# The overlap of node and edge work rebuilt in a graph-network layer: index rows by TensorE, a PSUM bank per kind, 24 last quads over 12 steps, two lists

**Profiler page.** How to read it: one execution, slowest core, us unless ns; L and a number is a source line. 1 busy time by engine, 2 the same in 40 slices (tenths; PEclk the granted TensorE clock), 3 DMA queues, 4 the chain that set the end, 5 groups by cost and what they waited for, 6 DMA issues and landing times.

```text
span 768.2 us, 13389 instructions
## 1 busy us (share of the span) xinstructions
PE 592.6 (77%) x3803; PEld 450.5 (59%) x3803; DVE 599.6 (78%) x2563; ACT 496.9 (65%) x1191; POOL 615.7 (80%) x607
## 2 busy tenths in 40 slices
PE   2999999999999998888797879999877777200210
PEld 2878788787878877656565657787544444200210
DVE  7999999999999999988876888888889886300400
ACT  4999999999999998877767545443567675000000
POOL 4788888888888877688788788878788888888884
PEclk9999999999999999998989969999999999555565
DMA  8699999999999988878868877657688897443332
GB/s 311 228 340 348 337 327 358 335 346 336 342 342 337 338 324 310 317 269 228 193 143 185 209 143 155 132 114 133 137 190 183 181 202 134 53 36 35 35 35 20
DMA packets 87416, 167.51 MB, mean 218 GB/s; under 512 B 10519, under 2 KB 61900, under 8 KB 75694
## 3 DMA queue, kind: packets, MB, share of 16 engines
q1 hardware_dynamic: 52062, 140.53, 53.2%
q0 software_dynamic: 35280, 26.11, 24.0%
HBM read 88.94 MB, written 77.66 MB: 217 GB/s over the span
## 4 chain that ended last, share of the span: by engine, by line
PE 50%; DVE 20%; POOL 13%; issue 7%; ACT 7%; DMA 3%; SPq 0%; POOLq 0%; DVEq 0%; PEldq 0%; ACTq 0%
PE ps L561 16%; POOL out_dram L463 11%; PE ps L548 9%; DVE stat L903 5%; DVE xs L898 5%; PE ps L592 5%; PE ps L599 5%; ACT hne L740 5%; PE ps L552 4%; PE ps L624 4%; PE ps L586 3%; PE ps L579 2%; DVE eqs L919 2%; ACT hn L723 2%; PE ps L626 1%
## 5 line engine op out<-in xcount | busy, mean ns | idle before, releaser
L463 POOL DMA_INDIRECT out_dram<-xdst,src_i x196 | 315.5, 1610 | 71.2 <-issue 48.7
L723 ACT ACTIVATE hn<-xs,chain 128x128 f32<-128x128 f32 x588 | 250.2, 486 | 1.5 <-DVE chain L881 1.5
L442 POOL DMA_INDIRECT xdst<-x_dram,dst_i x196 | 193.6, 988 | 35.4 <-issue 33.9
L561 PE MATMUL ps<-lw_sb,hT 128*128 128x128 f32 x1568 | 215.8, 282 | 0.0
L561 PEld LDWEIGHTS ps<-lw_sb,hT 128*128 128x128 f32 x1568 | 195.0, 196 | 2.8
L903 DVE BATCH_NORM_STATS2 stat<-xs 128x6 f32<-128x128 f32 x784 | 177.4, 273 | 1.6 <-DMA xs<-x_dram 1.6
L548 PE MATMUL ps<-ident,hn 128*128 128x128 f32 x784 | 128.2, 287 | 36.4 <-POOL hn L437 13.0
L898 DVE TENSOR_TENSOR xs<-ps,xs 128x512 f32<-128x512 f32 x196 | 133.6, 682 | 20.3 <-PE ps L561 11.7
L548 PEld LDWEIGHTS ps<-ident,hn 128*128 128x128 f32 x784 | 86.3, 143 | 83.7 <-issue 59.7
L437 POOL TENSOR_SCALAR hn<-xs,chain 128x128 f32<-128x128 f32 x196 | 103.4, 528 | 32.3 <-DVE chain L881 26.4
L919 DVE SCALAR_TENSOR_TENSOR eqs<-rows,src_f,before 128x384 bf16<-128x384 int32 x196 | 116.4, 609 | 2.4 <-DMA rows<-src_win_dram 2.4
(11 more groups left out here) (151 smaller groups left out, 547.2 us busy)
## 6 DMA issues: line engine op xcount, KB each, us to landing
xs<-x_dram SPq DMA_DIRECT2D x48, 1024.0 KB, 8.1
out_dram<-xs SPq DMA_DIRECT2D x43, 1024.0 KB, 5.2
rows<-src_win_dram SPq DMA_DIRECT2D x49, 384.0 KB, 4.2
y_dram<-xdst SPq DMA_DIRECT2D x49, 256.0 KB, 3.8
out_dram<-xs SPq DMA_DIRECT2D x12, 512.0 KB, 3.4
attr<-attr_t_dram SPq DMA_DIRECT2D x49, 100.0 KB
xdst<-x_dram,dst_i POOLq DMA_INDIRECT x196, 6.5
out_dram<-xdst,src_i POOLq DMA_INDIRECT x196, 3.7
```

The source lines that it names most:

```text
L442: nc.gpsimd.indirect_dma_start(xdst[:, t, :], None, x, bass.IndirectOffsetOnAxis(ap=dst_i[:, t:t + 1], axis=0)).then_inc(gathered[t // BAT ...
L463: nc.gpsimd.indirect_dma_start(out, bass.IndirectOffsetOnAxis(ap=sidx[:, t:t + 1], axis=0), xdst[:, t, :], None, compute_op=ALU.add).then_ ...
L561: last = nc.tensor.matmul(ps[:, bank, k * P:(k + 1) * P], hT[:, q, k * P:(k + 1) * P], lw_sb[:, :], start=(not odd and k == 0), stop=(odd ...
L723: last = nc.scalar.activation(hn[:, q, k, :], xs[:, s, t, :], ACT.Identity, bias=chain[:, s, 7, t:t + 1], scale=chain[:, s, 6, t:t + 1])
```

**Timings so far.**

- median of three runs (lowest, highest): 765.4 us (763.81, 766.9)
- profiled execution: its own time: 770.07 us
- its span, mean granted TensorE clock: 768.2 us, 0.897

**Reference program.**

```python
h = jnp.maximum(_layernorm(x, axis=-1), 0.0)               # x: 100000 nodes x 128
W = jax.nn.relu(edge_attr @ mlp_w1 + mlp_b1) @ mlp_w2 + mlp_b2   # edge_attr: 25000 edges x 50
messages = W * h[dst]
agg = jax.ops.segment_sum(messages, src, num_segments=h.shape[0])
return x + ((h + agg) @ lin_w + lin_b)
```

**Change tried.** The 24 last quads are spread over edge steps -1 to 10 as 4, 4, 4, 2, 0, 2, 2, 0, 2, 2, 0, 2. GpSimd norms five tiles in 16 instead of four up to quad 184 and none after, spreads the gathers over these 184 quads, and then only scatters. The row of sources comes from TensorE (eight transposes of a broadcast column per edge step, in two halves) instead of a DMA. PSUM banks, which rotated through two rings of four, are given out by kind. Two lists instead of four, of the first 40 tiles. The statistics of edge rows are finished per two groups instead of four. ScalarE copies the result rows of an edge step out one step earlier, and a batch is always stored whole.

```diff
-POOL_NORM = 1
-SHARED = 12
-LISTS = 4
-CHUNKS = 3
-EDGE_LAG = 2
+POOL_NORM = (1, 1, 1, 2)
+STEP_QUADS = (4, 4, 4, 2, 0, 2, 2, 0, 2, 2, 0, 2)
+LISTS = 2
+CHUNKS = 4
...
+    SHARED = next(g for g in range(NG) if stored_by(g, QA) == NB)
+    POOL_QUADS = QA + sum(STEP_QUADS[:3])
+    def t_bank(n):
+        return n % QUADS if n < QA else n % 2
+    def l_bank(n):
+        return QUADS + (n % QUADS if n < QA else n % 2)
+    Z_BANK, E_BANK, W_BANK, C_BANK, R_BANK, M_BANK = 2, 3, 6, 7, 4, 5
+    def pool_norms(n):
+        return POOL_NORM[n % QUADS] if n < POOL_QUADS else 0
...
 # GpSimd
-            for n in range(QA):
-                norm(n + 2)
-                for t in range(n * beside // QA, (n + 1) * beside // QA):
+            for n in range(POOL_QUADS):
+                if n + 2 < POOL_QUADS:
+                    norm(n + 2)
+                for t in range(n * ET // POOL_QUADS, (n + 1) * ET // POOL_QUADS):
                     gather(t)
-            norm(QA + 2)
-            for j in range(SHARED):
...
-            for t in range((SHARED - EDGE_LAG) * QUAD, ET):
+            for t in range(ET):
                 if t == ET - 4 * QUAD:
                     fetch_list()
                 scatter(t)
 # TensorE
+            def rows(g, h):
+                if g or h:
+                    pe.wait_ge(compared, 2 * g + h)
...
+                for k in range(QUAD):
+                    t = g * QUAD + 2 * h + k
+                    last = nc.tensor.transpose(ps[:, C_BANK, k * P:(k + 1) * P], src_w[:, t:t + 1].to_broadcast([P, P]),
+                                               ident[:, :])
+                last.then_inc(rows_ready, 1)
...
+            for j in range(-1, NG + 1):
+                quads = step_quads(j, QA)
+                for n in quads[0:1]:
+                    node_step(n)
                 if j + 1 < NG:
                     z(j + 1)
                     turn_edges(j + 1)
+                for n in quads[1:2]:
+                    node_step(n)
+                if j >= 1:
+                    e_lin(j - 1)
+                if j + 1 < NG:
+                    rows(j + 1, 0)
+                if 0 <= j < NG:
+                    w(j)
+                for n in quads[2:]:
+                    node_step(n)
+                if j + 1 < NG:
+                    rows(j + 1, 1)
 # VectorE
+            def compare(g, h):
+                dve.wait_ge(rows_ready, 2 * g + h + 1)
+                for k in range(2):
+                    t = g * QUAD + 2 * h + k
+                    ins = nc.vector.scalar_tensor_tensor(
+                        out=eqs[:, 2 * h + k, :], in0=ps[:, C_BANK, k * P:(k + IN_FLIGHT) * P], scalar=src_f[:, t:t + 1],
+                        in1=before[:, (TILES - IN_FLIGHT) * P:], op0=ALU.is_equal, op1=ALU.mult,
+                        accum_out=clash[:, t:t + 1])
+                ins.then_inc(compared, 1)
```

More of the change, by code:

```diff
@@ L43, in edge_tiles, with step_quads, stored_by, list_at @@
     return -(-edges // (P * QUAD)) * QUAD
[L46 to L93, removed]
+def step_quads(j, QA):
+    first = QA + sum(STEP_QUADS[:j + 1])
+    return range(first, first + (STEP_QUADS[j + 1] if j + 1 < len(STEP_QUADS) else 0))
+def stored_by(g, QA):
+    return (QA + sum(STEP_QUADS[:g + 2])) // QUADS
+def list_at(j, early):
+    m, chunk = divmod(j - early - 4, CHUNKS)
     return (m, chunk) if 0 <= m < LISTS else (None, None)
-def list_tiles(NB, NBA):
+def list_tiles(NB, QA, early):
     first, mean, var, spans = [], 0.0, 0.0, []
-    for t in range(SHARED * QUAD):
-        share = 1.0 - (NBA + t // (2 * QUAD)) / NB
+    for t in range(early * QUAD):
+        share = 1.0 - stored_by(t // QUAD, QA) / NB
         low = mean - 5 * math.sqrt(var)
@@ L117, in build, with before_last @@
     DUMP = x.shape[0]
-    QA = NQ - 2 * SHARED
+    QA = NQ - sum(STEP_QUADS)
     NBA = QA // QUADS
+    SHARED = next(g for g in range(NG) if stored_by(g, QA) == NB)
     EARLY = SHARED * QUAD
     TILES = LISTS + 1
[L122 to L133, removed]
+    NP = -(-NG // 2)
+    POOL_QUADS = QA + sum(STEP_QUADS[:3])
+    assert QA % QUADS == 0 and NBA > 40 and SHARED + 4 + CHUNKS * LISTS < NG and TILES >= IN_FLIGHT
+    assert all(n % 2 == 0 for n in STEP_QUADS)
+    spans = list_tiles(NB, QA, SHARED)
+    def t_bank(n):
[3 more added lines that the diff above has]
+    Z_BANK, E_BANK, W_BANK, C_BANK, R_BANK, M_BANK = 2, 3, 6, 7, 4, 5
+    def before_last(n, bank_of):
+        return max((m for m in range(max(0, n - QUADS), n) if bank_of(m) == bank_of(n)), default=None)
+    def pool_norms(n):
+        return POOL_NORM[n % QUADS] if n < POOL_QUADS else 0
     with ExitStack() as ctx:
@@ L262, in build @@
         e_hn = sem("e_hn")
+        z_done = sem("z_done")
+        z_relu = sem("z_relu")
+        e_turned = sem("e_turned")
+        e_relu = sem("e_relu")
+        rows_ready = sem("rows_ready")
+        compared = sem("compared")
+        w_done = sem("w_done")
+        msg_ready = sem("msg_ready")
+        y_done = sem("y_done")
+        y_ready = sem("y_ready")
+        ranked = sem("ranked")
+        rank_read = sem("rank_read")
+        filled = sem("filled")
+        list_read = sem("list_read")
         y_stored = [sem(f"y_stored{s}") for s in range(QUADS)]
         src_ready = sem("src_ready")
-        clash_ready = sem("clash_ready")
         off_ready = sem("off_ready")
@@ L314, in out_count @@
         def out_count(b):
-            return sum(16 if c < NBA else 32 for c in range(b % XSLOTS, b + 1, XSLOTS))
+            return 16 * (b // XSLOTS + 1)
         def y_count(s):
@@ L386, in _ @@
                 store(b)
[L387 to L399, removed]
+            for j in range(-1, NG + 1):
+                for n in step_quads(j, QA):
+                    b, q = divmod(n, QUADS)
+                    if q == 0 and b + AHEAD < NB:
+                        load(b + AHEAD)
+                    if q == QUADS - 1:
+                        store(b)
+                if 2 <= j + 3 < NG:
+                    load_attr(j + 3)
+                if j >= 1:
+                    store_y(j - 1)
             for s in range(QUADS):
@@ L528, in _ @@
             pe.wait_ge(loaded, PREP)
[L530 to L536, removed]
-                i, bank, emptied = dve_bank[kind, n]
-                if emptied:
-                    pe.wait_ge(dve_emptied, emptied)
-                return bank
             def turn(n):
@@ L557, in lin @@
                 q, odd = n % QUADS, n % 2 == 1
-                pe.wait_ge(act_emptied, a_place("t", n) + 1)
-                bank = dve_bank["l", n][1] if odd else dve_free("l", n)
+                pe.wait_ge(relu_done, n + 1)
+                held = before_last(n, l_bank)
+                if not odd and held is not None:
+                    pe.wait_ge(added, held + 1)
                 for k in range(QUAD):
-                    last = nc.tensor.matmul(ps[:, bank, k * P:(k + 1) * P], hT[:, q, k * P:(k + 1) * P], lw_sb[:, :],
+                    last = nc.tensor.matmul(ps[:, l_bank(n), k * P:(k + 1) * P], hT[:, q, k * P:(k + 1) * P], lw_sb[:, :],
                                             start=(not odd and k == 0), stop=(odd and k == QUAD - 1),
@@ L577, in z @@
                 pe.wait_ge(attr_loaded[g % 2], 16 * (g // 2 + 1))
-                bank = act_free("z", g)
-                nc.tensor.matmul(ps[:, bank, :], w1_sb[:, :], attr[:, g % 2, :], start=True, stop=True
-                                 ).then_inc(act_filled, 1)
+                if g >= 3:
+                    pe.wait_ge(y_ready, g - 2)
+                elif g:
+                    pe.wait_ge(z_relu, g)
+                else:
+                    pe.wait_ge(relu_done, QA - 1)
+                nc.tensor.matmul(ps[:, Z_BANK, :], w1_sb[:, :], attr[:, g % 2, :], start=True, stop=True
+                                 ).then_inc(z_done, 1)
@@ L582, in turn_edges @@
             def turn_edges(g):
                 pe.wait_ge(e_hn, g + 1)
-                bank = act_free("e", g)
+                if g:
+                    pe.wait_ge(e_relu, g)
+                else:
+                    pe.wait_ge(relu_done, QA)
                 for k in range(QUAD):
-                    last = nc.tensor.transpose(ps[:, bank, k * P:(k + 1) * P], hne[:, k, :], ident[:, :])
-                last.then_inc(act_filled, 1)
-            def w(g):
-                pe.wait_ge(act_emptied, a_place("z", g) + 1)
-                bank = dve_free("w", g)
-                nc.tensor.matmul(ps[:, bank, :], w2_sb[:, :], z_sb[:, g % 2, :], start=True, stop=True
-                                 ).then_inc(dve_filled, 1)
@@ new lines, in w @@
+            def w(g):
+                pe.wait_ge(z_relu, g + 1)
+                if g:
+                    pe.wait_ge(msg_ready, g)
+                else:
+                    pe.wait_ge(added, QA - 1)
+                nc.tensor.matmul(ps[:, W_BANK, :], w2_sb[:, :], z_sb[:, g % 2, :], start=True, stop=True
```

(143 more changed lines are left out.)

360 lines of the change are left out of this document (137 added, 223 removed).

**Forecast.** Node work bounds the kernel up to 327.6 us, then GpSimd's 196 scatters. First scatter at 365 us, 367 of scatters, 8 lag, 8 fetch and rests: last at 748 as before; savings at the end make 7 us less: 758 us, 744 to 773.

**After the run.** Slower: a run takes 8.8% more time than it did.

The changed kernel takes 833.0 us (median of four runs, 831.89 to 836.42), the kernel before 766.2 us beside it: ratio 1.0882, 95% interval 1.0836 to 1.0927. The profiled execution took 832.57 us, its span is 830.7 us, its mean granted clock 0.895.

What follows compares the result with a forecast made beforehand.

Steps and rivals of the forecast that it cites:

- the 34 us lost: Scatter stretch from 348.2 us: 196 scatters took 400 us where their own pace of 1.87 us gives 367.
- The first scatter comes 17 us later: Start of scatters: it needs the third four-quad step's message rows, so 365 us instead of 348.2.
- 2.65 steps of 14 us: From 327.6 us to the first scatter: 8.6 us per two-quad step, transposes 1.5 more, two more quads 3.8.
- the sum's terms: Edge steps before the first scatter: two-quad step 8.6 us, eight transposes add 1.5, two more quads 3.8.
- the sum: Whole kernel: late start, scatters at own pace, lag, fetch and rests, less savings at the end; 7 us less.
- Some 8 us of lag: Scatter stretch: nine steps with 1.3 quads each take TensorE over 8 us where four scatters take 7.5.
- nine steps of a little over 8 us: Steps behind the first scatter: 1.3 quads each, TensorE over 8 us per step, giving some 8 us of lag.
- 383: First to last scatter: 367 us at own pace, some 8 of lag, 8 for list fetch and rests.
- Two list scatters fewer: Kernel's end: two list scatters fewer and a smaller list product save 4 to 5 us.
- freer DMA queues a little more: Kernel's end: freer DMA queues may save a little beyond the 4 to 5 us; total 7 us less.
- Slower if the engines wait on each other in turn: First twenty groups: single banks serialize edge steps to 9 to 10 us, scatters starve, about 780 us; slower had chance 0.2.

**Why the prediction was wrong.**

The prediction was 758 us, 744 to 773, with slower at one chance in five; measured were 833 us, 8.8% slower. **The main cause is the order inside an edge step.** The change puts operations that wait for each other into the same step of TensorE, VectorE and ScalarE, where the kernel before had most of them a step apart, so the engines work in turn and the message rows come too late for the scatters. Order alone (one-hot matrices made first, ScalarE's norms two quads earlier, a square root later), with no work removed or added, the same PSUM banks and only four more SBUF buffers for one-hot matrices, recovered 50 of the 67 us: 833.0 to 783.0 us, in ratios to the kernel before 1.0882 (1.0836 to 1.0927) to 1.0161 (1.0112 to 1.0209). What the four buffers did by themselves was not tried; VectorE's waits for a free one were 7.0 us before they were added.

- *One scatter takes 1.87 us, and the norms and the broadcast loads beside the scatters cost most of the 34 us lost.* Right for the scatter and the norms: no norm stands between the scatters any more, and where message rows are ready they start 1.86 us apart. For the broadcasts it isn't shown. The scatters' waits for earlier ones to land fell from 18.2 to 7.0 us, but then they also came further apart; in the best order tried, which has no broadcasts either, these waits were 14.4 us.
- *The first scatter comes 17 us later, after 2.65 steps of 14 us.* The step was sized right: 38.8 us from the last store of the node stage (335.3 us) to the first message rows (374.1), 14.6 a step. The price of the quads in it holds too: with two quads to each step instead of four the same stretch took 27.9 us, 10.5 a step, where the sum's terms give 10.1. The start was still 27.5 us later, mostly because the node stage itself ended 7.7 us later than before, which the sum put at nothing; the first stores differ by 2.3 us between the two traces, and the rest was not tested.
- *Some 8 us of lag, nine steps of a little over 8 us.* **This is the step that failed.** The sum took a step for the busy time of its busiest engine. From 374.1 to 465.6 us the nine steps took 10.2 us each, though TensorE, first in the row below, was busy for only 7.8 of them (70.26 us of 91.5). The list steps behind them were not in the sum at all: 12.4 us each against 7.3 before, with fewer products. GpSimd waited 72.1 us for message rows, and the scatters took 437.6 us from first to last where the sum has 383.

```profile
374.10:465.60 91.50, 70.26 (x391) 48.34 (x390) 56.36 (x231) 53.90 (x126) 54.41 (x35) 0.91 0.48 96
```

- *Two list scatters fewer take 4 to 5 us off the end, freer DMA queues a little more.* Close for the first: 3.8. The 2 to 3 us more that the sum took off for the queues had no row behind them, and no run shows them.
- *Slower if the engines wait on each other in turn because of the single bank per kind, 9 to 10 us a step, 780 us.* The mechanism, engines working in turn, was the right one; its size was not, and its reason is at most a part. Single banks do make TensorE wait: its row transposes (L555) until VectorE's compares have emptied the one bank of rows, and its row product (L575) until ScalarE has emptied the bank that it shares with the first product. These are 16 of TensorE's 57 us of waits from 327 to 600 us, of which the longest four are:

```profile
PE ps L493 <- ACT hT L682: 22.9, 10, 4.7
PE ps L600 <- DVE xs L1086: 16.7, 8, 2.7
PE ps L555 <- DVE eqs L899: 9.0, 17, 2.7
PE ps L575 <- ACT z_sb L724: 7.0, 9, 1.5
```

The Trainium skill (Perfetto Trace Analysis, Optimization Strategy) says that the same gap repeating on an engine can mean that SBUF or PSUM is short. The trace agrees as far as these 16 us go. No run gave a kind another bank, so what the banks cost is not shown; the 50 us came back with the banks as they were.

Which ties they are, the runs show one by one. (1) VectorE makes the one-hot matrices of a list step (which pick the edges of a list) behind compares that wait for TensorE's rows, and TensorE's next step waits for these matrices. With the matrices made first the eight list steps took 63.8 us instead of 99.5, and the kernel 802.0 us. (2) The message is made in the step of its product. With the rows by DMA this tie alone held VectorE 47.7 us, and the kernel took 858.0 us; with the message a step later 0.2 us, and 796.5. (3) ScalarE takes the square root of edge statistics first in its step, which VectorE makes last in its own. With the root at the end of the step, and VectorE's work behind it a step later, 796.9 us (matrices first and norms earlier, not told apart from 802.0) became 783.0. The kernel before had the rows by DMA a step ahead and the message a step later; its root stood first in ScalarE's step too, but only in one step of four where the change has one of two.

One more tie shows in the traces, and no run undid it. In the kernel before ScalarE made the ReLU of a quad a step ahead of the product that reads it; in the changed kernel both are in the same step. TensorE's transposes (L493) wait for this ReLU, whose bank they take, and the product right behind them needs it too: 22.9 us from 327 to 600 us in the changed kernel, 14.4 in the best order tried; the trace of the kernel before shows no such wait.

How such a tie looks in the changed kernel (timeline of ScalarE, then of TensorE): ScalarE stands 4.2 us for VectorE's statistics, and TensorE, which needs the ReLU behind that root, the same 4.2 us.

```profile
362.10 0.21 ACT L706 ACTIVATE echain<-echain 128x8 f32<-128x8 f32 x1 [4.22 <-DVE echain L831]
```

```profile
358.48 1.06 PE L512 MATMUL ps<-lw_sb,hT 128*128 128x128 f32 x8
359.37 0.60 PE L555 MATMUL ps<-ident,src_w 128*128 128x128 f32 x4
364.19 1.08 PE L493 MATMUL ps<-ident,hn 128*128 128x128 f32 x4 [4.22 <-ACT hT L682]
365.07 1.91 PE L512 MATMUL ps<-lw_sb,hT 128*128 128x128 f32 x8
```

After the gap the eight products of L512 take 1.91 us where they took 1.06 before it: the granted clock is 1.00 from 355 to 359 us, and 0.50, the lower of the two levels, from 364.1 to 367.9. The Trainium skill (TensorE: Matmul & The Clock Gate, HAM oscillation) describes this for kernels whose matmuls wait between bursts; the trace agrees, with a granted clock of 0.74 in the list steps against 0.96 in those of the kernel before.

What stays open: about 12 us against the kernel before (783.0 against 770.8 us beside it) in the best order tried, and 22 us in the kernel with the rows by DMA, the message a step later, the norms earlier and the root later (793.0). So the orders tried don't explain the whole loss. In the best order the scatters take 390.3 us instead of 398.8 and the end is shorter, but the first scatter still comes 26.7 us late (374.9 us). Of that 7.3 us are the later end of the node stage, whose cause isn't shown; the rest, 19.4 us, are the longer steps ahead of the first scatter, which the sum had at 17.

**What to carry to other kernels.**

Before adding up busy times, follow one step of the software pipeline through all engines' programs and ask, for every wait, whether its signal comes from this step or from an earlier one; a chain of same-step waits costs the sum of its links, not its busiest engine. A gain on an engine that only consumes (here GpSimd's scatters) is worth nothing where its supply slows down. Cutting one of two parallel ties may show nothing, so undo them together before dropping the theory. And time a stage from its own beginning: with the quads spread evenly the first scatter came no earlier, but only because the stage before had ended 9.6 us later.

**What the runs showed of the hardware.**

Taking work from TensorE made the kernel slower. With the eight transposes per step replaced by a DMA, and the other tie left, the mean granted clock from 470 to 620 us was 0.64 (0.78 with them, from 470 to 600 us), and the kernel took 858.0 us instead of 833.0; the tie and the clock were not separated in that run.

The issue of one scatter took 1556 ns on average with the rows from TensorE, in PSUM, and 1589 to 1600 ns in the three kernels with rows by DMA, in SBUF, none of them with norms beside the scatters; in the kernel before it was 1610. Whether the DMA traffic or VectorE's reads make the difference was not tried. The compare itself takes as long from PSUM (611 ns) as from SBUF (609).
